# Four edits to the schedule of a fused two-layer transformer kernel: a float32r row maximum, one value projection moved, one vector copy moved, and a shorter expert-weight prefetch

**Profile.** One profiled execution on the slowest core, in us unless ns is written; L12 is line 12 of the kernel. 1 busy time (PEld: TensorE's weight loads), 2 busy tenths in 40 slices (PEclk: granted clock), 3 DMA queues, 4 the chain that ended last, 5 costly groups with the idle time before them and its releaser, 6 DMA issues.

```text
span 1374.1 us, 28004 instructions
## 1 busy us (share of the span) xinstructions
PE 1232.3 (90%) x9288; PEld 741.4 (54%) x9288; DVE 864.6 (63%) x3070; ACT 839.3 (61%) x1585; POOL 596.8 (43%) x774
## 2 busy tenths in 40 slices
PE   4868799999999999999999999999988888899991
PEld 1223355545555555455555555555655555799981
DVE  4374666666676767666766675675666566365584
ACT  3666577676767666776677666766453444465662
POOL 1000043333444334534453345335453545678895
PEclk8888999999999999999999999999998999999996
DMA  9033096000000000000000000000002012377852
GB/s 346 29 137 144 1 19 3 2 16 1 9 7 26 1 9 9 24 1 9 9 25 1 9 9 10 1 9 13 5 9 77 17 38 72 97 239 219 249 188 98
DMA packets 77740, 75.10 MB, mean 55 GB/s; under 512 B 42424, under 2 KB 53056, under 8 KB 77472
## 3 DMA queue, kind: packets, MB, share of 16 engines
q1 hardware_dynamic: 61824, 43.48, 14.7%
q10 hardware_dynamic: 11232, 20.45, 4.8%
q0 software_dynamic: 4544, 9.38, 1.9%
HBM read 41.48 MB, written 31.81 MB: 53 GB/s over the span
## 4 chain that ended last, share of the span: by engine, by line
PE 57%; DVE 16%; ACT 10%; POOL 8%; issue 7%; POOLq 2%; DMA 0%; ACTq 0%; SPq 0%; DVEq 0%
PE scores L1769 12%; PE outs L1787 9%; PE outs L1917 7%; PE work L1709 7%; PE work L1816 4%; DVE scores L1268 4%; PE scores L1904 3%; DVE ra L1261 3%; POOL choice_rows L914 3%; ACT a_buf L967 3%; PE scores L1738 2%; ACT ra L973 2%; POOL big L892 2%; PE work L1890 2%; PE work L1878 2%
## 5 line engine op out<-in xcount | busy, mean ns | idle before, releaser
L1268 DVE CUSTOM_DVE_ANT_0 scores<-scores,mask_qk 128x512 f32<-128x512 f32 (+3 forms) x512 | 238.6, 517 | 155.2 <-PE scores L1738 154.1
L811 POOL TENSOR_SCALAR_AFFINE_SELECT big<-big 128x256 f32<-128x256 f32 x256 | 101.3, 408 | 462.8 <-ACT big L961 432.6
L961 ACT ACTIVATE big<-scores 128x1024 f32<-128x1024 f32 (+1 forms) x192 | 169.7, 885 | 213.5 <-PE scores L1769 213.5
L967 ACT ACTIVATE a_buf<-scores 128x1024 f32<-128x1024 f32 x256 | 248.0, 1028 | 46.1 <-PE scores L1904 46.0
L1769 PE MATMUL scores<-ra 64*128 64x512 f32 (+3 forms) x1536 | 182.7, 353 | 9.7 <-ACT a_buf L967 3.7
L829 POOL TENSOR_TENSOR big<-big 128x768 f32<-128x768 f32 x64 | 116.7, 1824 | 111.3 <-DVE neg_max_hl L1285 44.9
L1787 PE MATMUL outs<-big 128*64 128x512 f32 (+3 forms) x1024 | 153.4, 442 | 0.2 <-DVE yT L1292 0.2
L1769 PEld LDWEIGHTS scores<-ra 64*128 64x128 f32 x1536 | 119.5, 187 | 59.9 <-issue 39.0
L1917 PE MATMUL outs<-a_buf 128*16 128x512 f32 x1024 | 144.3, 638 | 2.3 <-ACT a_buf L967 2.2
L1261 DVE TENSOR_TENSOR ra<-work,ra 128x512 fp32r<-128x512 f32 x128 | 88.3, 690 | 87.5 <-ACT ra L973 87.5
L1047 ACT ACTIVATE big<-scores,b_sb 128x128 f32<-128x128 f32 x312 | 88.3, 367 | 52.7 <-PE scores L1971 52.5
(11 more groups left out here) (225 smaller groups left out, 2304.7 us busy)
## 6 DMA issues: line engine op xcount, KB each, us to landing
a_buf<-in_w ACTq DMA_DIRECT2D x78, 256.0 KB, 3.8
sorted_rows<-xrows SPq DMA_DIRECT2D x34, 520.0 KB, 6.8
qkT<-sorted_rows SPq DMA_DIRECT2D x78, 65.0 KB, 3.8
a_buf<-in_x SPq DMA_DIRECT2D x8, 256.0 KB, 2.7
a_buf<-in_x_T SPq DMA_DIRECT2D x8, 256.0 KB, 3.1
x_rows<-x SPq DMA_DIRECT2D x8, 256.0 KB, 2.0
a_buf<-in_w SPq DMA_DIRECT2D x1, 2048.0 KB, 8.0
ra<-x_rows SPq DMA_DIRECT2D x8, 256.0 KB
```

The lines of the kernel that those rows point to most:

```text
L961: activation(prob1(g, i), d[:, :, 0:256] if i == 2 else d, ACT.Exp, scale=SCALE1).then_inc(unit_free("pair", g, i), 1)
L967: activation(prob0(c)[:, i * 1024:(i + 1) * 1024], unit_wait(act, "cosine", c, i), ACT.Exp).then_inc(unit_free("cosine", c, i), 1)
L1268: return v.tensor_tensor_reduce(scores_, scores_, mask_qk[:, SEQ - width:SEQ], -1.0, 3e38, ALU.add, ALU.min, neg_max[:, qt, j:j + 1])
```

**Old kernel.**

| | value |
|---|---|
| median time of the kernel | 1375.84 us |
| profiled execution, own time / span | 1375.84 / 1374.1 us |
| mean granted TensorE clock | 0.966 |
| TensorE busy, whole span | 1232.3 us (90%) |
| VectorE, ScalarE, GpSimd busy | 63%, 61%, 43% |
| 600 to 900 us: TensorE / VectorE / ScalarE busy | 290.58 / 208.09 / 206.38 us |
| 1060 to 1180 us: TensorE / VectorE / ScalarE busy | 104.64 / 71.05 / 50.87 us |
| 1220 to 1280 us (expert tiles): TensorE busy | 57.18 us |
| 300 to 1060 us: wait of transposes L1890 for VectorE (L1261 and L1314) | 1.7 and 2.0 us |
| W1 loads on ScalarE's queue | 78, 256 KB each, 3.8 us to landing |

**Computes.**

```python
x = x + L0_attn(layernorm(x))    # 16 heads of 8, cosine attention
x = x + L0_ffn(layernorm(x))     # 8 experts of 32, top 1
x = x + L1_attn(layernorm(x))    # 16 heads of 64, causal softmax
x = x + L1_ffn(layernorm(x))     # 8 experts of 512, top 2, layernorm(x + out)

# L1_attn
q, k, v = (einsum('ntc,hdc->nhtd', x, w) for w in (w_q, w_k, w_v))
a = softmax(where(causal, q @ k.T / 8, -inf))
y = (a @ v) @ w_o

# L1_ffn
top2_vals, top2_idx = top_k(x @ Wg + bg, 2)
h = gelu(x @ W1[e] + b1[e]);  y_e = h @ W2[e] + b2[e]
out = sum of the two chosen y_e, weighted by softmax(top2_vals)
```

**Modification.** Four edits. (1) `pick` and `neg_max_T`, the stationary and the moving operand of the matmul that adds the maxima, become float32r instead of bfloat16. (2) In step 7 the value projection `("v", f, 2, 0)` and its copy move ahead of the projection `q`, where it stood between the transposes `qT` and `kT`. (3) In step 6 VectorE executes `ranks_moved`, which frees the bank of `rank`, after `lo_part("k")` and `normalize` instead of right behind `maxima_parts`. (4) W1 tiles are requested 6 ahead instead of 10; the first 6 are issued together in step 6 of the last full pass, ahead of ScalarE's `inverse_sums`, where 10 were issued two at a time in steps 1 to 5.

```diff
--- before.py
+++ after.py
@@ -51,7 +51,7 @@
 ROW = DIM + 2
 RING = 12
 BIAS_PARTS, SEL_ROWS = 3, 4
-W1_RING, W1_AHEAD = RING, 10
+W1_RING, W1_AHEAD = RING, 6
 FILL = TILES * CHOICES
 SPARE = EXPERTS
 
@@ -185,6 +185,8 @@
         add(l1, ("v", l1, 3, 1))
     if p == 5:
         add(h, ("qkv0", h, 2))
+    if p == 7:
+        add(f, ("v", f, 2, 0))
     add(o.pair(2), ("q", o.pair(2)))
     add(o.pair(-1), ("sum", o.pair(-1)))
 
@@ -206,9 +208,7 @@
     if p in (1, 3, 5):
         add(s, ("qT", s, p // 2 + 1))
     if p == 7:
-        add(h, ("qT", h, 0))
-        add(f, ("v", f, 2, 0))
-        add(h, ("kT", h, 0))
+        add(h, ("qT", h, 0), ("kT", h, 0))
     if p == 1:
         add(t, ("projB", t))
     if p == 2:
@@ -293,7 +293,7 @@
         ident = ident_r[:].bitcast(F32)
         ident_b = sb("ident_b", [P, P], BF16)
         mask_qk = sb("mask_qk", [P, SEQ])
-        pick = sb("pick", [P, P], BF16)
+        pick = sb("pick", [P, P], F32R)
         ones = sb("ones", [P, D1])
         rank = sb("rank", [P, EXPERTS])
         prior = sb("prior", [P, P], BF16)
@@ -342,7 +342,7 @@
         x2_lo = sb("x2_lo", [P, SEQ], F32R)
         neg_max = sb("neg_max", [P, TILES, 2])
         neg_max_hl = sb("neg_max_hl", [P, TILES, P], BF16)
-        neg_max_T = sb("neg_max_T", [P, 2, SEQ], BF16)
+        neg_max_T = sb("neg_max_T", [P, 2, SEQ], F32R)
         ra = sb("ra", [P, 8 * SEQ], F32R)
         rsum1 = sb("rsum1", [P, SEQ])
         yT = sb("yT", [P, YT_SLOTS, SEQ])
@@ -1089,6 +1089,8 @@
                     values_moved(l1, 3, 1)
                 if p == 5 and h is not None:
                     qkv_moved(h, 2)
+                if p == 7 and f is not None:
+                    values_moved(f, 2, 0)
                 if o.cosine(0) is not None and p == GELU_STEP:
                     cosine_exp(o.cosine(0))
                 if o.pair(2) is not None:
@@ -1097,6 +1099,10 @@
                     hi_part("q", q_hi, o.pair(2))
                 if o.pair(0) is not None:
                     score_exp(o.g, 2)
+                if (o.i, p) == (LAST_PASS - 1, 6):
+                    act.wait_ge(tables_ready, 1)
+                    for n in range(W1_AHEAD):
+                        weights_wanted(n)
                 if o.pair(-1) is not None:
                     inverse_sums(o.pair(-1))
                     sums_inverted(o.pair(-1))
@@ -1114,8 +1120,6 @@
                     cosine_exp(o.cosine(1))
                 if p == 0 and l1 is not None:
                     values_moved(l1, 0, 1)
-                if p == 7 and f is not None:
-                    values_moved(f, 2, 0)
                 if p == 5 and f is not None:
                     w = work_wait(act, "x2T", f)
                     copy(x2_hi[:], w).then_inc(x_hi, 1)
@@ -1123,10 +1127,6 @@
                     parts_copied(s, p // 2 + 1)
                 if (o.i, p) == (-2, 6):
                     weights_hi_parts()
-                if o.i == LAST_PASS - 1 and 1 <= p <= W1_AHEAD // 2:
-                    act.wait_ge(tables_ready, 1)
-                    weights_wanted(2 * p - 2)
-                    weights_wanted(2 * p - 1)
 
             def standardized(b):
 
@@ -1540,8 +1540,6 @@
                     maxima_parts(o.pair(1))
                 if p == 4 and t is not None:
                     logits_moved(t)
-                if p == 6 and t is not None:
-                    ranks_moved(t)
                 if p in (1, 3, 5) and s is not None:
                     parts_split(s, p // 2 + 1)
                 if p == 7 and h is not None:
@@ -1598,6 +1596,7 @@
                 if p == 5 and o.pair(-1) is not None:
                     normalize(o.pair(-1))
                 if p == 6 and t is not None:
+                    ranks_moved(t)
                     slots1(t)
                     gates1(t)
                 if p == 6 and l1 is not None:
@@ -2046,6 +2045,9 @@
                     values1_rows(l1, 3, 1)
                 if p == 5 and h is not None:
                     qkv0(h, 2)
+                if p == 7 and f is not None:
+                    values1_rows(f, 2, 0)
+
                 if o.cosine(0) is not None and p == GELU_STEP:
                     cosines(o.cosine(0))
                 if o.pair(2) is not None:
@@ -2087,9 +2089,6 @@
                     operand_transposed(0, s, p // 2 + 1)
                 if p == 7 and h is not None:
                     operand_transposed(0, h, 0)
-                if p == 7 and f is not None:
-                    values1_rows(f, 2, 0)
-                if p == 7 and h is not None:
                     operand_transposed(1, h, 0)
                 if p == 1 and t is not None:
                     projection_out("projB", t, range(4, PAIRS))
```

**After the run.** The edit cost 1.5% of the run time.

The changed kernel takes 1397.68 us (median of four, 1394.64 to 1401.63) beside 1376.82 us for the kernel before (1375.31 to 1379.51): 20.9 us slower, a ratio of 1.015 with a 95% interval of 1.012 to 1.0179.

The account below looks back on a forecast made before the run. TensorE was taken to bound the passes, busy 290.58 of 300 us between 600 and 900. The terms summed as 7 + 4.5 - 2 = 9.5 us slower, 1385.3 us; the forecast was 1385 us, range 1373 to 1392.

Parts of the forecast that it names:

- both places where TensorE waits: Transposed maxima waiting for the rank copy in six passes, 7 us; maxima and output projection in the last full pass, 4.5 us.
- two terms: Rank copy behind the normalization, 7 us over six passes; W1 issues and bank waits in the last full pass, 4.5 us.
- a saving that did not come: First-layer transposes: the moved value projection may save most of their short waits, counted as 2 us saved.
- The wait for the rank bank: Rank copy behind the normalization: transposed maxima start 1.2 us later, in six passes 7 us.
- The last full pass: Six W1 issues, 4.2 us, ahead of the inversion; maxima and output projection wait for their banks: 4.5 us slower.
- Six tiles ahead is enough: W1 prefetch: a load lands in 3.8 us, and issues taken from steps 1 to 5 stood in ScalarE's idle time.
- The moved value projection, 2 us saved: First-layer transposes: most of their short waits, 1.7 us and 2.0 us over seven batches, may go; 2 us saved.
- float32r, 0: Matmul adding the maxima: float32r and bfloat16 stream at the same pace, so the change counts 0.
- The two rows used for float32r: Profile rows for a 128-column matmul, 227 ns in bfloat16 and 218 ns in float32r, cited for little change.
- The rival: 256 score blocks: format changes cost TensorE some 40 ns each; one type saves 15 us, 1370 us; chance of faster 0.17.

Follow-up runs that it names:

- second comparison: The changed kernel timed once more without any edit, against the kernel before: 1395.67 us, ratio 1.0133 (1.0109 to 1.0157), 17.0 us slower.

**Why the prediction was wrong.**

The forecast was slower, by 9.5 us, at most 16 us; measured were 20.9 us, and 17.0 us in a second comparison. The direction was right, and both places where TensorE waits were named. The steps that failed are the sizes of two terms, which left out the lower clock behind a stall and the gaps between DMA issues, and a saving that did not come.

The main cause of the outcome: TensorE's small results share two PSUM banks in strict turn, and two edits put other work in front of the copy that frees a bank which TensorE needs next: on VectorE a normalization ahead of the copy of `rank`, on ScalarE six W1 issues ahead of the inversion of the sums. With the rank copy moved alone the kernel took 1389.76 us, 11.4 us more than before; with the prefetch edit alone 1385.02 us, 6.7 us more. Their sum, 18.1 us, lies inside the intervals of both measurements of the whole change.

- **The wait for the rank bank, put at 1.2 us in each of six steps, 7 us in all.** One wait is 1.21 us, as forecast. The term is too small all the same: the move alone cost 11.4 us (interval 9.1 to 13.8). Its trace shows five such waits (6.1 us), a sixth that the following step makes up for, and in the last full pass 1.08 us more with a projection behind it of 5.47 us instead of 3.79 us. The forecast counted the waits and not what the clock can do after them. Of the 11.4 us these rows show 6.1 + 1.1 + 1.7 = 8.9 us, and the 1.7 us not in every execution (after the same wait, the changed kernel without its prefetch edit had a projection of 3.84 us); the rest was not located. That profiled execution was the fastest of its four, 1387.69 us, 9.4 us above before.
- **The last full pass, put at 4.5 us.** The six W1 issues were priced as three pairs of 1.40 us, 4.2 us; in one go they took 5.66 us, and TensorE stood 5.7 us. The price left out the gaps between the pairs: one issue takes 0.35 us but starts some 1.05 us behind the one before it, in a pair as in a row of six, so a pair lasts 1.05 + 0.35 = 1.40 us and six last 5 x 1.05 + 0.35 = 5.6 us. Missing too was the granted clock: it fell to 0.50 during the stall, and the output projection behind it took 5.63 us instead of 3.79 us with the prefetch edit alone, 5.19 and 6.79 us in the two profiles of the whole change. With the prefetch edit alone the stretch grows by 5.1 us of waiting (5.75 instead of 0.64) and 1.8 us of slower matmuls, 6.9 us, where 6.7 us were timed; with the rank copy's 0.9 us, and 1.4 to 3.0 us of slower matmuls, it is 7.4 to 9.0 us in the whole change, up to twice the forecast. That the order was at fault and not the burst was shown by moving the same six issues behind the inversion: 1377.98 us beside 1378.71 us.
- **Six tiles ahead is enough.** Right: with only the depth changed the kernel took 1380.81 us beside 1378.31 us, a ratio of 1.0007 with 1 inside its interval.
- **The moved value projection, 2 us saved, and float32r, 0.** The saving did not show in the time. With the prefetch edit undone the changed kernel took 1388.96 us beside the 1389.76 us of the rank copy alone, not told apart; the waits of the first-layer transposes were still 1.7 us and 2.0 us in the whole change. The traces of these two kernels, one execution each, show a net gain of 0.4 us over six passes: against the rank copy alone, the kernel with the other two edits is 0.68 us behind at the second of the 64 copies of the maxima and 0.25 us at the 48th. By the last it is 2.8 us behind: 0.7 us comes at the start of the seventh pass, and 1.7 us where most of the sixth wait is not made up for. Why stays open. The two edits were not timed apart from each other. The two rows used for float32r, of different lines, were a poor witness: the 128-column matmul with the maxima went from 227 to 272 ns, while its float32r neighbours went from 299 to 253 ns, and nothing of it that these runs resolve reached the time.
- **The rival, that a change of number format between matmuls costs TensorE 15 us, and its removal makes the kernel faster (1370 us).** Refuted with the same run: with float32r, the moved value projection and the rank copy the kernel took 1388.96 us, with the rank copy alone 1389.76 us, a difference far from 15 us.

Also, the range (1373 to 1392 us) reached only 6.7 us above its sum of 1385.3 us, little room for a term that was missing from it.

**What to carry to other kernels.**

Where buffers are used in turn, an instruction's price is set by who waits for its position in the queue: a copy of 0.18 us, two places later, cost TensorE 1.2 us in each of five passes. Before moving DMA issues on a compute engine, look at what stands right behind them: six issues cost 6.7 us ahead of a copy that frees a bank, and behind it nothing that the runs resolve. And a stall of the tensor engine is to be priced with the matmuls after it at the lower clock, not by its own length alone.

"DMA: Bandwidth & Descriptors" of the Trainium skill advises under "Rules for kernel authors" to issue a DMA early and wait on it late; the runs here agree that the loads themselves can be hidden (1380.81 us with 6 requested ahead, 1378.31 us with 10, not told apart). These runs add that issuing takes its engine's time: 5.66 us of ScalarE for six.

**What the runs showed beyond that.**

The length that the timeline prints for DMA issues in a row runs from the start of the first to the end of the last, gaps included, and cannot be multiplied. One pair, where the view shows its two issues apart:

```profile
1139.14 0.34 ACTq L1037 DMA_DIRECT2D a_buf<-in_w  x1
...
1140.18 0.35 ACTq L1037 DMA_DIRECT2D a_buf<-in_w  x1
```

The issues start 1.04 us apart and take 0.35 us each, 1.4 us for the pair; six in one go took 5.66 to 5.97 us. (The kernel is the one with the rank copy alone.)

Executions of one program can differ by more than the effect of an edit: the first profiled execution of the changed kernel took 1410.89 us, 13 us over the median of its timed runs, with 8.5 us of waits for one line in the tiles where the second profile has 3.7 us.
